# Graph 1's first GNN layer in side buffers beside graph 0's second, with new orders before and behind the loop

## The chip, the core and the metric

One core of a Trainium2 chip runs the kernel. TensorE (PE) multiplies and transposes into eight PSUM banks; VectorE (DVE), ScalarE (ACT) and GpSimd (POOL) work on the results; SyncE (SP) issues the DMAs. Each engine works through its own list of instructions in order and waits on semaphores for the others. The metric is the device time of one execution in microseconds (us), the median of several runs. PE's loads of weights are shown as PEld.

## What is computed

32 graphs of 256 nodes with 384 features, each with an adjacency matrix of 256 x 256. Per graph:

```python
h = relu(layernorm(x))
for l in range(2):                                  # GNN layers
    u = masks(h @ (h @ W_left[l].T).T, h @ (h @ W_right[l].T).T) / sqrt(384)
    d = exp(u) * adj
    ctx = (d / (d.sum(2) + 1e-10)) @ (h @ W_lin[l].T + b_lin[l])
    h = relu((ctx - mean) / (std + 1e-3) * ln_a[l] + ln_b[l])
x = x + h
c = relu(layernorm(x))
q, k, v = c @ Wq.T, c @ Wk.T, c @ Wv.T + bv         # 12 heads of 32
p = softmax(q @ k.T * 384 ** -0.5 + 2 * adj)        # rows of zeros give 0
x = x + (p @ v) @ Wo.T + bo
```

## The kernel before

Every graph goes through steps, and each engine has a hand-searched list of steps, written as `(graph, step, ...)` in the tables before the loop (`TENSOR_FIRST`, `SCALAR_FIRST`, `VECTOR_FIRST`, `GPSIMD_FIRST`, `SYNC_FIRST`), as `(graphs behind, step, ...)` in those of the loop (`..._ORDER`, graphs 4 to 30) and as `(graphs from the end, step, ...)` in those behind it (`..._LAST`). In the loop four graphs are in work at once at different stages.

Products in full precision are made of three passes: an operand is split into a rounded high part (ACT) and the rest (DVE or POOL), as `hT_hi` and `hT_lo`. The steps of GNN layer l, with part s:

- T (l, s): PE transposes the nodes' features; ACT writes `hT_hi`, DVE `hT_lo` (line 792).
- G (l, c), c = 0 to 2: the left and right products; ACT writes `g_hi`, DVE `g_lo`.
- H (l, s): the linear product; DVE adds the bias, ACT writes `h_lin_hi` (HH), POOL `h_lin_lo` (HL).
- U (l, s): the attention scores; DVE applies the mask, ACT takes exp (E), POOL multiplies by the adjacency (E), ACT writes `att_hi` (EH), POOL `att_lo` (EL, line 636).
- X (l, s): attention times `h_lin` on PE (line 1067); DVE takes the statistics (lines 799 to 807), POOL the root; N (l, s) on DVE normalizes (lines 814 to 820) and, in layer 1, adds the residual (line 828).

Then CLa (statistics of the second pre-norm, line 782), CNORM (line 856), CT (transposes, split in DVE's line 792 too), QK and V (projections; SP spreads q and k over `qk_stack` by DMA), S (scores; DVE line 930), A, R and RS (row maxima, reciprocal, row scale), EX (exp on ACT), SC (scaling; on ACT, in the last graph on POOL, line 656), P (transposes), O and Y (outputs). W (k) splits weight k: SP loads it into one of three rooms (`weight_room`, `prob_t`, `prob`), ACT writes `w_hi`, DVE `w_lo` (line 836). LNXa, LNXp, LNXb are the first pre-norm. `ldx`, `ldan`, `ldat`, `ldres`, `ldac` are SP's loads of x, of the adjacency (plain and transposed), of the residual and of the attention's adjacency.

There is one set of GNN buffers (`hT`, `g`, `h_lin`, `att`, `z`, ...). So ACT's T of the next layer or graph waits until U of the one before is read (`layer_before`, lines 485 to 487 and in ACT's T), and DVE's H until X is through. In the loop this costs nothing visible, since the steps of other graphs lie between. Before the loop, graph 0 has no other graph beside it.

`WARM_FIRST` and `WARM_LAST` name the places in PE's lists where matmuls with no result of use (fillers, line 1010) stand: `index: (bank, count)`. One filler is two records in the trace. Lines 1025, 1074, 1100, 1110 and 1122 are PE's T, CT, S, P and O; line 981 is every other product.

## Time and profile before

| | us |
|---|---|
| median of 3 runs (1838.68 to 1841.07) | 1839.91 |
| the profiled execution | 1839.17 |
| its span, first to last instruction | 1837.5 |
| PE busy in the span | 1813.0 (99%) |
| DVE busy | 1633.5 (89%) |
| ACT busy | 1315.3 (72%) |
| POOL busy | 584.4 (32%) |

The loop's first PE step starts at 157.4 us of the span and the list behind the loop at 1660.0. PE's busy time contains the fillers, and its matmuls overlap: one record's time is longer than its distance from the next. So PE's steps are measured here from start to start.

### The profile page before, as it was taken

The page shows a single profiled execution, that of the slowest core. Times are in us where ns is not written, and L with a number is a line of the kernel's source. Part 1 is how long each engine was busy: PE and PEld are TensorE (multiplying, and loading weights), DVE is VectorE, ACT ScalarE, POOL GpSimd, SP SyncE. Part 2 cuts the span into 40 slices and gives each one's busy share as a digit, 9 for nine tenths or more (in the row PEclk, how much of TensorE's full clock was granted, in tenths as well). Part 3 has the DMA queues.
Part 4 walks back from the last instruction along what each step waited for, and adds up shares of the span by engine and source line. Part 5 has one row for each costly group of instructions (what it writes and reads, how often), then busy time and mean ns, then how long its engine had stood idle before and what let it go on. Part 6 is the DMA issues. An engine that isn't in the chain of part 4 may idle for free.

```text
span 1837.5 us, 47661 instructions
## 1 busy us (share of the span) xinstructions
PE 1813.0 (99%) x13982; PEld 1722.9 (94%) x13982; DVE 1633.5 (89%) x5290; ACT 1315.3 (72%) x3731; POOL 584.4 (32%) x865
## 2 busy tenths in 40 slices
PE   8999999999999999999999999999999999999997
PEld 8999999999999999999999999999999999999986
DVE  6899899999899999899998899998999998998985
ACT  4377776787677777777777767776777877777875
POOL 2333223233222333323332322332323332323315
PEclk9999999999999999999999999999999999999999
DMA  5222332222332222332232322223322223322222
GB/s 212 70 78 89 102 111 81 87 83 83 111 111 74 87 90 83 111 104 73 76 104 88 111 95 82 74 87 107 111 74 94 83 83 111 111 69 85 80 76 93
DMA packets 146013, 171.64 MB, mean 93 GB/s; under 512 B 9392, under 2 KB 132272, under 8 KB 145840
## 3 DMA queue, kind: packets, MB, share of 16 engines
q1 hardware_dynamic: 145968, 171.09, 28.5%
q8 instruction: 22, 0.36, 0.1%
q14 instruction: 23, 0.19, 0.0%
HBM read 57.80 MB, written 12.58 MB: 38 GB/s over the span
## 4 chain that ended last, share of the span: by engine, by line
PE 94%; DVE 3%; POOL 1%; issue 1%; ACT 1%; DMA 0%; POOLq 0%; SPq 0%; DVEq 0%; ACTq 0%
PE ps_bank L981 65%; PE ps_bank L1110 9%; PE ps_bank L1067 7%; PE ps_bank L1122 5%; PE ps_bank L1100 5%; PE ps_bank L1025 2%; PE ps_bank L1074 1%; POOL prob L656 1%; DVE neg_t L930 0%; DMA prob_t<-in_w 0%; DVE any_t L938 0%; PE ps_bank L1010 0%; DVE z L820 0%; ACT prob L738 0%; POOL att_lo L636 0%
## 5 line engine op out<-in xcount | busy, mean ns | idle before, releaser
L747 ACT ACTIVATE prob<-prob,row_scale 128x256 f32<-128x256 f32 x744 | 333.5, 503 | 148.7 <-DVE row_scale L951 148.5
L738 ACT ACTIVATE prob<-neg_t,neg_max 128x256 f32<-128x256 f32 x768 | 382.8, 502 | 66.6 <-PE ps_bank L1110 33.2
L930 DVE CUSTOM_DVE_ANT_0 neg_t<-ps_bank,adj_c 128x256 f32<-128x256 f32 x768 | 292.4, 419 | 52.8 <-PE ps_bank L1100 41.1
L758 ACT ACTIVATE prob_t<-ps_bank 128x512 f32<-128x512 f32 x384 | 225.0, 596 | 96.4 <-PE ps_bank L1110 88.0
L938 DVE TENSOR_REDUCE any_t<-neg_t 128x2 f32<-128x512 f32 x384 | 259.0, 675 | 0.3 <-issue 0.2
L1110 PE MATMUL ps_bank<-ident,prob 128*128 128x128 f32 x1536 | 218.3, 274 | 7.5 <-POOL prob L656 6.1
L641 POOL TENSOR_TENSOR h_lin_lo<-h_lin,h_lin_hi 128x384 fp32r<-128x384 f32 x128 | 121.1, 947 | 259.0 <-ACT h_lin_hi L711 259.0
L1110 PEld LDWEIGHTS ps_bank<-ident,prob 128*128 128x128 f32 x1536 | 180.1, 142 | 17.1 <-issue 10.6
L698 ACT ACTIVATE g_hi<-ps_bank 128x512 fp32r<-128x512 f32 x192 | 114.2, 595 | 94.2 <-PE ps_bank L981 94.2
L981 PE MATMUL ps_bank<-hT_hi,w_hi_left 128*128 128x256 f32 x576 | 167.5, 291 | 3.6 <-DVE hT_lo L792 3.1
L981 PE MATMUL ps_bank<-hT_hi,w_lo_left 128*128 128x256 f32 x576 | 161.1, 280 | 0.0
L981 PE MATMUL ps_bank<-hT_lo,w_hi_right 128*128 128x256 f32 x576 | 161.0, 279 | 0.0
L981 PE MATMUL ps_bank<-hT_hi,w_hi_right 128*128 128x256 f32 x576 | 160.9, 279 | 0.0
L981 PE MATMUL ps_bank<-hT_hi,w_lo_right 128*128 128x256 f32 x576 | 160.8, 279 | 0.0
L981 PE MATMUL ps_bank<-hT_lo,w_hi_left 128*128 128x256 f32 x576 | 160.8, 279 | 0.0
L1100 PE MATMUL ps_bank<-qk_stack 128*128 128x256 f32 x768 | 158.2, 296 | 1.2 <-ACT prob_t L758 0.7
L624 POOL TENSOR_TENSOR acc<-x,vecs 128x384 f32<-128x384 f32 x64 | 67.8, 1080 | 275.2 <-DMA out<-acc 275.2
L738 ACT ACTIVATION_READ_ACCUMULATOR prob<-neg_t,neg_max 128x1 f32 x768 | 147.4, 192 | 0.0
L647 POOL TENSOR_TENSOR std<-mean_var,power 128x1 f32<-128x1 f32 x128 | 70.4, 550 | 232.6 <-DVE mean_var L805 232.6
L865 DVE TENSOR_TENSOR g_lo<-ps_bank,g_hi 128x512 fp32r<-128x512 f32 x192 | 131.1, 684 | 8.0 <-ACT g_hi L698 7.8
L631 POOL TENSOR_TENSOR att<-att,adj_tr 128x256 f32<-128x256 f32 x128 | 94.2, 736 | 132.5 <-ACT att L702 132.5
L981 PE MATMUL ps_bank<-g_hi,hT_hi 128*128 128x384 f32 x384 | 133.7, 348 | 1.6 <-DVE g_lo L865 1.6
(127 smaller groups left out, 5795.7 us busy)
## 6 DMA issues: line engine op xcount, KB each, us to landing
qk_stack<-qk_parts SPq DMA_DIRECT2D x384, 256.0 KB, 2.6
x_in<-in_x SPq DMA_DIRECT2D x32, 384.0 KB, 3.1
x<-in_x SPq DMA_DIRECT2D x32, 384.0 KB, 3.1
out<-acc SPq DMA_DIRECT2D x32, 384.0 KB, 2.5
adj_n<-in_adj SPq DMA_DIRECT2D x32, 256.0 KB, 2.9
adj_tr<-in_adj_t SPq DMA_DIRECT2D x32, 256.0 KB, 2.8
adj_c<-in_adj SPq DMA_DIRECT2D x32, 256.0 KB, 2.8
weight_room<-in_w SPq DMA_DIRECT2D x4, 576.0 KB, 3.8
```

Of the source, the lines that this page charges most:

```text
L641: pool.tensor_tensor(h_lin_lo[:, s, :], h_lin[:, s, :], h_lin_hi[:, s, 0:H].bitcast(F32), ALU.subtract)\
L698: act.activation(g_hi[:, c, :], banks[BANK[step]][:, :], ACT.Copy).then_inc(gnn_hi[l].sem, 1)
L738: ins = act.activation(prob[:, k % PROB_BUFS, i, :], neg_t[:, k % 2, i, :], ACT.Exp, bias=neg_max[:, col:col + 1], scale=-1.0, accum_out=r ...
L747: ins = act.activation(prob[:, k % PROB_BUFS, i, :], prob[:, k % PROB_BUFS, i, :], ACT.Copy, scale=row_scale[:, col:col + 1])
L758: act.activation(prob_t[:, :, 2 * pr:2 * pr + 2, qb * P:(qb + 1) * P], banks[BANK[step]][:, :].rearrange("p (a b m) -> p a b m", a=NB, b=2 ...
L865: dve.tensor_tensor(g_lo[:, c, :], banks[BANK[step]][:, :], g_hi[:, c, :].bitcast(F32), ALU.subtract).then_inc(gnn_free[l].sem, 1)
L930: ins = dve.tensor_tensor_reduce(neg_t[:, k % 2, i, :], banks[BANK[step]][:, i * NODES:(i + 1) * NODES], adj_c[:, qb, :], -2.0, BIG, ALU.a ...
L938: dve.tensor_reduce(any_t[:, 2 * k:2 * k + 2], neg_t[:, k % 2, :, :], AX.X, ALU.max, apply_absolute_value=True).then_inc(any_ready.sem, 1)
L981: ins = pe.matmul(dst, stationary(a, c), moving(b, c), start=i == 0, stop=i == len(terms) - 1)
L1067: ins = pe.matmul(tile[:, 0:cols], att_parts[a][:, j, col:col + P], lin_parts[b][:, j, 0:cols], start=i == 0, stop=i == len(terms) - 1)
L1100: ins = pe.matmul(tile[:, i * NODES:(i + 1) * NODES], qk_stack[:, c % 2, head, 0, col:col + P], qk_stack[:, c % 2, head, 1, :], start=True ...
L1110: ins = pe.transpose(tile[:, col:col + P], prob[:, k % PROB_BUFS, i, b * P:(b + 1) * P], ident[:, :])
```

## The change

Graph 1's layer 0 gets a set of buffers of its own, laid over tensors that graph 0's attention uses only later (`side_gnn`); the rest of the kernel uses the old set. Graph 1 also gets a mask and a transposed adjacency of its own, the latter in `weight_room`. With them graph 1's layer 0 needn't wait for graph 0's layer 1, and its steps stand among those in the new lists before the loop. In return graph 0's CT, QK, V and A (DVE, ACT), P (ACT) and the first two spread DMAs (SP) wait until graph 1's layer 0 has left the shared tensors. The last weight goes to another room. All lists before and behind the loop are new, with the same steps in another order; those of the loop and `BANK` are not touched. Cut to its core:

```diff
 WARM_FIRST = {
-    0: (0, 12), 2: (0, 8), 9: (0, 15), 11: (1, 13), 13: (1, 4), 22: (1, 5),
+    0: (0, 12), 2: (0, 7), 9: (0, 15), 11: (1, 8), 31: (1, 15), 33: (1, 19), 62: (3, 5),
 }
 WARM_LAST = {
-    119: (4, 9), 125: (6, 5), 129: (3, 5), 169: (7, 3),
+    119: (4, 3), 120: (4, 5), 123: (4, 10), 154: (4, 3), 162: (3, 4), 169: (7, 3),
 }
 TENSOR_FIRST = (
-    (0, "U", 0, 0), (0, "U", 0, 1), (0, "X", 0, 0), (0, "X", 0, 1), (0, "T", 1, 0), (0, "T", 1, 1), (0, "G", 1, 0),
-    (0, "G", 1, 1), (0, "G", 1, 2), (0, "H", 1, 0), (0, "H", 1, 1), (0, "U", 1, 0), (0, "U", 1, 1), (1, "T", 0, 0),
-    (1, "T", 0, 1), (1, "G", 0, 0), (0, "X", 1, 0), (0, "X", 1, 1), (1, "G", 0, 1), (1, "G", 0, 2), (1, "H", 0, 0),
-    (1, "H", 0, 1), (1, "U", 0, 0), (0, "CT", 0), (0, "CT", 1), (1, "U", 0, 1), (0, "QK", 0), (0, "QK", 1),
-    (1, "X", 0, 0), (1, "X", 0, 1), (0, "V", 0), (0, "V", 1), (1, "T", 1, 0), (1, "T", 1, 1), (0, "QK", 2),
+    (0, "U", 0, 0), (0, "U", 0, 1), (0, "X", 0, 0), (0, "X", 0, 1), (1, "T", 0, 0), (1, "T", 0, 1), (0, "T", 1, 0),
+    (1, "G", 0, 0), (0, "T", 1, 1), (1, "G", 0, 1), (0, "G", 1, 0), (0, "G", 1, 1), (0, "G", 1, 2), (0, "H", 1, 0),
+    (0, "H", 1, 1), (0, "U", 1, 0), (0, "U", 1, 1), (1, "G", 0, 2), (1, "H", 0, 0), (1, "H", 0, 1), (1, "U", 0, 0),
+    (1, "U", 0, 1), (0, "X", 1, 0), (0, "X", 1, 1), (1, "X", 0, 0), (1, "X", 0, 1), (0, "CT", 0), (0, "CT", 1),
+    (1, "T", 1, 0), (1, "T", 1, 1), (0, "QK", 0), (1, "G", 1, 0), (0, "QK", 1), (1, "G", 1, 1), (0, "V", 0),
...
 TENSOR_LAST = (
-    (2, "O", 0), (2, "S", 8), (2, "S", 9), (2, "P", 5), (2, "S", 10), (2, "P", 6), (2, "P", 7), (2, "S", 11),
-    (1, "CT", 0), (1, "CT", 1), (1, "QK", 0), (2, "P", 8), (2, "O", 1), (2, "P", 9), (1, "QK", 1), (2, "P", 10),
+    (2, "O", 0), (2, "P", 5), (2, "S", 8), (2, "S", 9), (1, "CT", 0), (1, "CT", 1), (2, "P", 6), (2, "P", 7),
+    (2, "S", 10), (2, "S", 11), (1, "QK", 0), (2, "P", 8), (2, "P", 9), (2, "O", 1), (1, "QK", 1), (2, "P", 10),
...
 VECTOR_FIRST = (
-    (0, "CLa"), (1, "G", 0, 1), (1, "G", 0, 2), (0, "CNORM"), (1, "H", 0, 0), (1, "H", 0, 1), (0, "CT", 0),
-    (0, "CT", 1), (1, "U", 0, 0), (1, "U", 0, 1), (2, "LNXa"), (0, "QK", 0), (1, "X", 0, 0), (1, "X", 0, 1),
-    (1, "N", 0, 0), (1, "N", 0, 1), (1, "T", 1, 0), (1, "T", 1, 1), (0, "QK", 1), (0, "V", 0), (0, "V", 1),
+    (0, "G", 0, 1), (1, "LNXa"), (0, "G", 0, 2), (0, "H", 0, 0), (0, "W", 3), (1, "LNXb"), (0, "H", 0, 1),
+    (0, "U", 0, 0), (0, "U", 0, 1), (0, "W", 4), (0, "W", 5), (0, "W", 6), (0, "X", 0, 0), (0, "X", 0, 1),
+    (0, "N", 0, 0), (1, "T", 0, 0), (1, "T", 0, 1), (0, "T", 1, 0), (0, "N", 0, 1), (0, "W", 7), (0, "T", 1, 1),
+    (1, "G", 0, 0), (0, "W", 8), (2, "LNXa"), (0, "G", 1, 0), (0, "G", 1, 1), (0, "G", 1, 2), (1, "G", 0, 1),
+    (0, "H", 1, 0), (0, "H", 1, 1), (0, "U", 1, 0), (0, "U", 1, 1), (1, "G", 0, 2), (1, "H", 0, 0), (2, "LNXb"),
+    (1, "H", 0, 1), (0, "W", 9), (1, "U", 0, 0), (1, "U", 0, 1), (0, "X", 1, 0), (0, "X", 1, 1), (0, "N", 1, 0),
+    (0, "N", 1, 1), (1, "X", 0, 0), (0, "CLa"), (1, "X", 0, 1), (0, "CNORM"), (1, "N", 0, 0), (1, "N", 0, 1),
+    (0, "CT", 0), (0, "CT", 1), (1, "T", 1, 0), (1, "T", 1, 1), (0, "QK", 0), (0, "QK", 1), (0, "V", 0),
...
 VECTOR_LAST = (
-    (1, "N", 1, 0), (1, "N", 1, 1), (2, "R", 7), (2, "RS", 6), (2, "RS", 7), (1, "CLa"), (2, "S", 8), (2, "S", 9),
-    (1, "CNORM"), (2, "A", 8), (2, "S", 10), (1, "CT", 0), (1, "CT", 1), (2, "R", 8), (2, "RS", 8), (2, "A", 9),
+    (1, "N", 1, 1), (2, "RS", 6), (1, "CLa"), (2, "S", 8), (2, "R", 7), (2, "RS", 7), (1, "CNORM"), (2, "A", 8),
+    (2, "S", 9), (1, "CT", 0), (2, "R", 8), (1, "CT", 1), (2, "RS", 8), (2, "R", 9), (2, "A", 9), (2, "RS", 9),
...
 SYNC_FIRST = (
-    (0, "ldx"), (0, "W", 0), (0, "W", 1), (0, "W", 2), (0, "ldan"), (0, "ldat"), (0, "VEC"), (0, "W", 3),
-    (0, "W", 4), (1, "ldan"), (0, "ldres"), (0, "W", 5), (1, "ldx"), (0, "W", 6), (0, "W", 7), (0, "ldac"),
-    (0, "W", 8), (0, "W", 9), (1, "ldat"), (2, "ldx"), (0, "stack", 0), (1, "ldres"), (0, "stack", 1),
+    (0, "ldx"), (0, "W", 0), (0, "W", 1), (0, "W", 2), (0, "ldan"), (0, "ldat"), (0, "VEC"), (1, "ldx"),
+    (0, "W", 3), (1, "ldan"), (0, "W", 4), (0, "W", 5), (0, "W", 6), (0, "W", 7), (2, "ldx"), (0, "W", 8),
+    (1, "ldat"), (0, "ldres"), (0, "W", 9), (0, "stack", 0), (1, "ldres"), (0, "ldac"), (0, "stack", 1),
...
+        side_gnn = Gnn(
+            "_side", (oT_hi[:, :, :], oT_lo[:, :, :]),
+            tuple(qk_stack[:, i, 0:KC, :, :].rearrange("p c a n -> p c (a n)") for i in range(2)),
+            v[:, :, :], blocks_of(qk_parts[:, :, :].rearrange("p a n -> p (a n)"), 0, H + 2),
+            blocks_of(cT_lo[:, :, :].rearrange("p c n -> p (c n)"), 0, H),
+            blocks_of(flat(neg_t), 0, 3 * P), qk_stack[:, 0, KC, :, :], qk_stack[:, 1, KC, :, :],
+            blocks_of(flat(prob_t), KC * H, H))
+        masks = [sb(f"mask{i}", [P, NB, 3 * P]) for i in range(2)]
+        adjs_tr = [sb("adj_tr", [P, NB, NODES])[:, :, :], blocks_of(weight_room[:, :], 0, NODES)]
+
+        def beside(g):
+            return isinstance(g, int) and g == 1
+
+        def gnn(g, l):
+            return side_gnn if beside(g) and l == 0 else main_gnn
...
+        room_of = [k % len(room) for k in range(len(WEIGHTS) - 1)] + [1]
...
         def layer_before(g, l):
 
+            if beside(g):
+                return (0, 1) if l else (0, 0)
             return (g, 0) if l else (g - 1, 1)
+
+        def waits_for_before(g, l):
+            return not (beside(g) and l == 0)
...
             def load_adj_tr(g):
-                if att_ready[1].due(g, 0):
+                if beside(g):
+
+                    sp.wait_ge(weight_lo, 7)
+                elif att_ready[1].due(g, 0):
...
             def stack_parts(g, c):
+                if isinstance(g, int) and g == 0 and c < 2:
+
+                    sp.wait_ge(gnn_full[0].sem, gnn_full[0].at(1, LAYER_TILES))
...
-                    if gnn_full[m].due(h, last_u):
+                    if waits_for_before(g, l) and gnn_full[m].due(h, last_u):
                         act.wait_ge(gnn_full[m].sem, gnn_full[m].at(h, last_u))
...
                 elif kind == "QK":
                     c = step[1]
+                    if isinstance(g, int) and g == 0 and c == 0:
+
+                        act.wait_ge(gnn_full[0].sem, gnn_full[0].at(1, LAYER_TILES))
...
                 elif kind == "P":
+                    if isinstance(g, int) and g == 0 and k == 0:
+
+                        act.wait_ge(gnn_full[1].sem, gnn_full[1].at(1, tile_index("T", NB)))
...
                 elif kind == "CT":
                     s = step[1]
+                    if isinstance(g, int) and g == 0 and s == 0:
+
+                        dve.wait_ge(gnn_full[0].sem, gnn_full[0].at(1, LAYER_TILES))
...
```

DVE's V (0) and A (0) of graph 0 get the same wait as CT (0). GpSimd sets one more constant at the start, and the other engines wait for a count of 6 instead of 5.

## Rows read from the trace of the kernel before

**Rows 1.** The page: its head, and a group (mean ns behind the bar).

```profile
span 1837.5 us, 47661 instructions
...
L930 DVE CUSTOM_DVE_ANT_0 neg_t<-ps_bank,adj_c 128x256 f32<-128x256 f32 x768 | 292.4, 419 | 52.8 <-PE ps_bank L1100 41.1
```

**Rows 2.** Stretches: length, each engine's busy us (instructions), PE clock, DMA share, GB/s.

```profile
30.00:40.00 10.00, 9.02 (x58) 8.65 (x59) 6.92 (x18) 2.14 (x3) 2.27 (x4) 0.83 0.35 125
...
120.00:140.00 20.00, 19.93 (x162) 18.05 (x161) 19.11 (x61) 14.37 (x43) 6.49 (x9) 1.00 0.20 67
...
1776.00:1790.00 14.00, 11.10 (x99) 9.78 (x97) 12.56 (x46) 12.15 (x37) 1.75 (x3) 1.00 0.23 77
```

**Rows 3.** PE's timeline before the loop: start, us, engine, line, work [idle before <-releaser].

```profile
24.10 3.51 PE L1010 MATMUL ps_bank<-ident 128*128 128x128 f32 x30
...
30.54 1.01 PE L1067 MATMUL ps_bank<-h_lin_hi,att_lo 128*128 128x386 f32 x2 [2.11 <-POOL att_lo L636]
...
33.27 3.39 PE L1010 MATMUL ps_bank<-ident 128*128 128x128 f32 x26
...
38.85 0.36 PE L981 MATMUL ps_bank<-hT_hi,w_hi_left 128*128 128x256 f32 x1 [0.39 <-issue]
...
51.57 0.82 PE L1025 MATMUL ps_bank<-ident,x_in 128*128 128x128 f32 x6
...
54.47 0.36 PE L981 MATMUL ps_bank<-hT_hi,w_hi_left 128*128 128x256 f32 x1 [0.96 <-DVE hT_lo L792]
...
78.25 0.44 PE L981 MATMUL ps_bank<-w_hi_v,cT_hi 128*128 128x384 f32 x1 [0.58 <-DVE z L807]
```

**Rows 4.** DVE's timeline before the loop.

```profile
26.74 1.35 DVE L836 TENSOR_TENSOR w_lo_right<-prob_t,w_hi_right 128x1152 fp32r<-128x1152 f32 x1
28.01 1.89 DVE L836 TENSOR_TENSOR w_lo_lin<-prob,w_hi_lin 128x1152 fp32r<-128x1152 f32 x1
...
37.62 1.13 DVE L792 SCALAR_TENSOR_TENSOR hT_lo<-ps_bank,hT_hi 128x384 fp32r<-128x384 f32 x2 [0.71 <-ACT hT_hi L693]
...
58.09 0.56 DVE L799 BATCH_NORM_STATS2 stats<-ps_bank 128x6 f32<-128x384 f32 x1
...
59.53 0.55 DVE L799 BATCH_NORM_STATS2 stats<-ps_bank 128x6 f32<-128x384 f32 x1
...
60.99 0.15 DVE L814 SCALAR_TENSOR_TENSOR rstd<-std,eps_sum 128x1 f32<-128x1 f32 x1
...
64.29 1.02 DVE L782 BATCH_NORM_STATS2 c_stats<-x 128x6 f32<-128x384 f32 x2
...
65.75 1.28 DVE L865 TENSOR_TENSOR g_lo<-ps_bank,g_hi 128x512 fp32r<-128x512 f32 x2
66.95 0.86 DVE L856 TENSOR_SCALAR c_norm<-x,c_mv,c_rstd 128x384 f32<-128x384 f32 x2
...
69.89 1.02 DVE L792 SCALAR_TENSOR_TENSOR cT_lo<-ps_bank,cT_hi 128x384 fp32r<-128x384 f32 x2 [1.15 <-ACT cT_hi L718]
...
79.56 0.15 DVE L814 SCALAR_TENSOR_TENSOR rstd<-std,eps_sum 128x1 f32<-128x1 f32 x1
...
80.48 0.15 DVE L814 SCALAR_TENSOR_TENSOR rstd<-std,eps_sum 128x1 f32<-128x1 f32 x1
```

**Rows 5.** The chain that ended last, merged pieces: start, us, what.

```profile
121.64 2.12 PE ps_bank L981 x18
...
127.40 2.13 PE ps_bank L1067 x12
```

**Rows 6.** POOL's timeline before the loop.

```profile
26.74 3.74 POOL L636 TENSOR_TENSOR att_lo<-att,att_hi 128x256 fp32r<-128x256 f32 x2
...
102.13 1.44 POOL L636 TENSOR_TENSOR att_lo<-att,att_hi 128x256 fp32r<-128x256 f32 x2 [0.56 <-ACT att_hi L707]
```

**Rows 7.** POOL's timeline in the last graph.

```profile
1813.36 1.82 POOL L656 TENSOR_SCALAR prob<-prob,row_scale 128x256 f32<-128x256 f32 x2 [0.59 <-DVE row_scale L951]
1816.00 10.87 POOL L656 TENSOR_SCALAR prob<-prob,row_scale 128x256 f32<-128x256 f32 x12 [0.82 <-DVE row_scale L951]
```

157 lines of the change are left out of this document (94 added, 63 removed), and 290 rows, old and new, of tables (GPSIMD_FIRST, GPSIMD_LAST, SCALAR_FIRST, SCALAR_LAST).

## Prediction

> **What bounds the kernel now.** I read the page first: a span of 1837.5 us [rows 1], with TensorE (PE) busy in nearly all of it. The same PE work has to be done after the change, so I only ask where PE has none to do; the views for that are the table by stretches and PE's own timeline. The loop (graphs 4 to 30) keeps its orders, banks and instructions. What can move lies before it and behind it.
>
> Before the loop PE's timeline shows graph 0 alone on the chip. Its X steps wait 2.11 us for GpSimd's `att_lo` [rows 3]. At 33.27 they are through; fillers follow, and the first product of layer 1 starts at 38.85: 5.6 us with only two T steps in it (two take 0.82 us with their tail, at 51.57, so about 0.3 each). From 52.2 to 54.47 stand fillers and a wait again, though graph 1 is there by then. At 78.25 comes a short wait of 0.58 us [rows 3]. The reader is to see that fillers are lost time as an idle stretch is: 30 records, which are 15 fillers, from 24.10 to 27.5, so 0.226 us each.
>
> From 80 us on PE is full, but VectorE (DVE) nearly is as well: 19.11 of 20 us from 120 to 140 [rows 2]. So DVE is the engine to watch in whatever the change moves.
>
> **What the change does to the start.** I follow PE's new list and put under each step the work of the engine that releases it.
>
> *To the end of X (0,0,1) at 33.3* little differs: 12, 7 (8 before) and 15 fillers, the same loads of the first weights. DVE runs three weight splits in front of X (W4, W5, W6) where it ran two and a pre-norm. I put 0 here; the other end is in the second rival.
>
> *The gap at 33.3 shrinks.* Before, DVE ran N00, N01 and two T splits, and PE started at 38.85. Now the side buffers let T of graph 1 pass when N00 is done: one N less (0.92 us, 79.56 to 80.48) and none of the 0.71 us in which DVE waited for ScalarE's `hT_hi` [rows 4]. 38.85 - 0.92 - 0.71 = 37.2 for G (1,0,0): 1.6 us saved. The gap at 52.2 goes too, 2.2 us.
>
> *PE then runs without a hole.* G, H and U of a layer take 12.7 us (38.85 to 51.57 [rows 3]). Here are two layers and one T, so X (0,1,0) starts at 37.2 + 25.4 + 0.3 = 62.9. Two X take 2.13 us [rows 5]; the first is through at about 64.2 (1.06 us, and 0.2 us for `att_lo`).
>
> *Here the new hole opens.* What could fill the wait behind X (0,1) has been used up: layer 0 of graph 1 stands at the same stage as layer 1 of graph 0. QK0 of graph 0, the next long product, waits in DVE's new list behind this chain [rows 4]: X10 and X11 of graph 0 (58.09 to 59.53 for one: 1.44, so 2.88 us), N10 and N11 with the residual (60.99 to 64.29: 3.30), X00 of graph 1 (1.44), the second pre-norm's statistics (64.29 to 65.75: 1.46), X01 of graph 1 (1.44), the normalization (0.86), N00 and N01 of graph 1 (1.84) and two splits of cT (1.02). The sum is 14.2 us, so QK0 starts at 64.2 + 14.2 = 78.4. Meanwhile PE has three X, two CT and two T: 3.2 + 4 x 0.3 = 4.4 us. The other 9.8 us are holes. Fillers stand in them (15 before X00, 19 before CT: 7.7 us) and cost nothing as long as they fit.
>
> *The balance* is read at 78.25, where PE starts V in the old trace [rows 3]. The old order has finished QK0 and QK1 of graph 0 there, 2.12 us each [rows 5]; the new one, at 78.4, neither, but it has T (1,1,0) and T (1,1,1) done, 0.6 us. The rest is equal. So the new order owes 4.24 - 0.6 + 0.15 = 3.8 us. The same count by holes: from 33.27 to 78.25 the old PE loses 45.0 us less 35.7 of work (two layers 25.4, four X 4.26, two QK 4.24, six short steps 1.8), 9.3; the new one 45.1 less 32.1 (no QK, eight short steps), 13.0.
>
> *Behind QK0* I put 0, between -3.8 and +1.1. For a gain: DVE has done 7.0 us more by then (the pre-norm of graph 2, 1.46 + 0.86; X and N of graph 1, 2.88 + 1.84). Against it: five fillers more before X (1,1,0), 1.1 us. PE was busy for 19.93 of 20 us from 120 to 140 [rows 2], which leaves little to win back; that row is the nearest, so 0.
>
> *Added waits.* ScalarE's QK0, DVE's CT0, V0 and A0 and SyncE's spread DMAs of graph 0 now wait for X01 of graph 1 on PE, as side buffers lie in `qk_stack`, `v`, `neg_t`, `cT_lo` and `prob_t`. X01 is through over 5 us before QK0 by the chain above, and CT0 stands behind N01 of graph 1 on DVE in any case: 0. Were X01 late, DVE's whole list would stand behind CT0. ScalarE's P0 waits for T (1,1,1), which stands ahead of QK0 on PE: 0. On SyncE the load of W8, `adj_tr` of graph 1 and the residual now stand behind the load of graph 2's x, which waits for T (1,0,1) at about 36; ScalarE's G (0,1,0) stands behind W8. PE has four G queued there (8.5 us) ahead of the step that needs that split: 0, and beyond this cover as much as W8 is late. One memset and one count more before the start: nothing that a row here shows.
>
> **The end** has new orders of the same steps and no side buffers. DVE normalizes graph 31 ahead of one score step that stood before it (2 x 0.42 us [rows 1]), so QK0 comes 0.8 us earlier; V1 ahead of S0 and a row scale behind a later reciprocal give about as much back. Then GpSimd's 12 scale steps of 1.82 us set the pace, with 0.59 and 0.82 us of waits among them [rows 7]. I put 0, between -8.6 (first rival) and +2.
>
> **The sum.** The profiled execution took 1839.17 us (the span and 1.7 around it), 0.7 under the median of 1839.91. 1839.17 + 3.8 (start) + 0 (behind QK0) + 0 (end) = **1843.0**, 3.1 over the median. About 0.2%, 3.7 us, is what this measurement tells from no change: 1836.2 to 1843.6 is no change.
>
> **Rivals.** *First, faster: the end wins more than the start loses.* From 1776 to 1790 PE is busy for 11.10 of 14 us [rows 2], 19 fillers (4.3 us) included: 7.2 us are lost in front of QK0 of the last graph. The new list puts CT of graph 31 ahead of P6, P7, S10 and S11. If all of the loss went and GpSimd's waits (1.4 us) too, 1843.0 - 8.6 = 1834.4; with four fifths of it 1836. For it: the normalization does move forward. Against it: 18 fillers stand there in the new list, and the chain X, N, pre-norm, CT on DVE is no shorter. It decides if QK0 of graph 31 starts over 6 us earlier, counted from the loop's end.
>
> *Second, slower: the weight splits hold GpSimd.* Two `att_lo` took 3.74 us beside two weight splits, and 1.44 alone [rows 6]; the second split itself took 1.89 us instead of 1.35 [rows 4]. So each split costs GpSimd 1.15 us. Now a third lies before X (0,0), and W9 lies before the U steps of graph 1 with GpSimd's `h_lin_lo` and `att_lo` beside it. Both spots feed X, and X starts the 14.2 us chain: 2 x 1.15 = 2.3, 1845.3. It decides if GpSimd still has an operation to do when the third split starts. The clock can fall in that stretch as well: after the idle 2.11 us the old trace was granted 0.83 on the mean from 30 to 40 [rows 2, 3], so 3.4 of 10 us at 1.2 GHz instead of 2.4. Once more in the new hole it costs at most 1.7 us: 1847.0.
> The Trainium skill (SBUF — State Buffer, section "SBUF: two separate sides") says that VectorE and GpSimd share a port pair which one operation locks for its whole length, VectorE's with two SBUF inputs among them. The trace agrees (3.74 against 1.44 us). By that rule each extra split holds GpSimd for its own full length, an estimate of 2 x 1.35 us: 1845.7 instead of 1845.3.
>
> *Third, no change: the debt is paid back.* DVE is busy for 95.6% of the stretch from 120 to 140 [rows 2]. If PE is held up by DVE from QK0 to the loop, the 7.0 us that DVE has done earlier let PE catch up on all 3.8 us: 1839.2. Against it: PE is hardly idle there. It decides if the old PE loses 3.8 us or more between 78 and the loop.
>
> **How the numbers follow.** The forecast, with 1840.5 to 1845 as its own range: 0.35. The first rival 0.25, of which 0.20 lies under 1836.2. The second 0.25, all above 1843.6. The third 0.15. No change: 0.22 of the forecast, 0.05 of the first rival, the third, 0.42. Slower: 0.13 of the forecast and the second, 0.38. Faster: 0.20. The range goes from inside the first rival to the end of the second, 1835 to 1847; about 0.1 is left out on either side.
>
> **What would show it.** Right: G (1,0,0) starts near 37; PE runs without a hole to about 63; then come ten us of holes and fillers to QK0 near 78, with DVE busy throughout; the loop starts 3 to 4 us later. Wrong: QK0 of graph 0 before 75, or a loop that starts no later than in the old trace (the chain is shorter, or the debt is paid back); X (0,0,1) through well after 33.3 (second rival); start and loop as forecast but not the time (the end).

## The result, and the profile after

The change makes the kernel slower: 1857.69 us (median of 4 runs, 1856.41 to 1860.1) against 1839.3 us of the kernel before beside it (4 runs), a ratio of 1.0102 with a 95% interval of 1.009 to 1.0114. That is 18 us, and I had forecast 3.8. The profiled execution of after took 1860.1 us, 20.9 more than before's.

The page of after, its head and the group that answers to [rows 1]:

```profile
span 1858.4 us, 47781 instructions
...
L1008 DVE CUSTOM_DVE_ANT_0 neg_t<-ps_bank,adj_c 128x256 f32<-128x256 f32 x768 | 292.7, 418 | 55.1 <-PE ps_bank L1181 38.2
```

Stretches of after (columns as in [rows 2]). The last one is the end's stretch, which lies some 19 us later than before:

```profile
10.00:20.00 10.00, 8.72 (x58) 8.70 (x59) 6.13 (x10) 3.24 (x6) 2.28 (x6) 0.83 0.97 341
...
30.00:40.00 10.00, 7.62 (x33) 7.33 (x34) 6.39 (x13) 0.13 (x1) 4.41 (x4) 0.66 0.19 59
80.00:84.00 4.00, 1.79 (x13) 1.18 (x13) 3.86 (x9) 0.98 (x2) 2.80 (x4) 0.99 0.01 2
84.00:88.00 4.00, 3.81 (x19) 3.06 (x18) 2.54 (x5) 0.98 (x2) 0.00 (x0) 0.58 0.00 0
120.00:140.00 20.00, 20.00 (x168) 18.42 (x167) 18.32 (x60) 16.02 (x48) 6.58 (x13) 1.00 0.01 4
1795.00:1809.00 14.00, 12.14 (x106) 10.38 (x104) 12.38 (x47) 11.56 (x36) 1.51 (x3) 1.00 0.22 76
```

PE's timeline of after, which answers to [rows 3]. L1088 are fillers, L1148 X, L1155 CT, L1107 T, L1059 the other products:

```profile
25.64 3.51 PE L1088 MATMUL ps_bank<-ident 128*128 128x128 f32 x30
30.27 0.60 PE L1148 MATMUL ps_bank<-h_lin_hi,att_hi 128*128 128x386 f32 x2 [1.12 <-ACT att_hi L764]
...
33.34 1.01 PE L1148 MATMUL ps_bank<-h_lin_hi,att_lo 128*128 128x386 f32 x2 [2.12 <-POOL att_lo L687]
...
36.07 3.62 PE L1088 MATMUL ps_bank<-ident 128*128 128x128 f32 x16
...
41.74 0.35 PE L1059 MATMUL ps_bank<-oT_hi,w_hi_left 128*128 128x256 f32 x1 [1.07 <-DVE oT_lo L856]
...
67.01 0.52 PE L1148 MATMUL ps_bank<-h_lin_hi,att_hi 128*128 128x386 f32 x2
...
69.73 3.51 PE L1088 MATMUL ps_bank<-ident 128*128 128x128 f32 x30
...
74.62 0.96 PE L1148 MATMUL ps_bank<-qk_parts,qk_stack 128*128 128x386 f32 x4 [0.67 <-POOL qk_stack L687]
...
76.13 4.41 PE L1088 MATMUL ps_bank<-ident 128*128 128x128 f32 x38
...
82.00 0.55 PE L1155 MATMUL ps_bank<-ident,c_norm 128*128 128x128 f32 x3 [0.54 <-DVE c_norm L921]
83.81 1.80 PE L1107 MATMUL ps_bank<-ident,prob_t 128*128 128x128 f32 x6 [1.26 <-DVE prob_t L885]
...
85.67 0.55 PE L1059 MATMUL ps_bank<-cT_hi,w_hi_q 128*128 128x256 f32 x1
```

The reader sees the shape that I forecast: a start of layer 0 of graph 1 at 41.74 in place of 54.47 [rows 3], no hole up to X (0,1,0) at 67.01, and then a hole full of fillers and waits up to QK0 at 85.67. Each of its pieces but one is longer than forecast. In this table each column after the first is the length from the event before it, in us, worked out from the starts of PE's steps in the traces; "rest" runs from the last of 27 iterations to the last Y product.

| | X (0,0,1) through | to G (1,0,0) | to X (0,1,0) | to QK0 | to the loop | loop begins | 27 iterations | rest |
|---|---|---|---|---|---|---|---|---|
| forecast | 33.3 | 3.9 | 25.7 | 15.5 | 82.8 | 161.2 | 1502.7 | 173.8 |
| after | 36.28 | 5.46 | 25.27 | 18.66 | 85.77 | 171.44 | 1507.0 | 176.0 |
| after less forecast | +3.0 | +1.6 | -0.4 | +3.2 | +3.0 | +10.2 | +4.3 | +2.2 |

The kernel before has 157.44, 1502.7 and 173.8 in the last three columns. So of the 20.9 us of the profiled executions 14.0 lie in the start (3.8 forecast, 10.2 not), 4.3 in the loop, whose code and tables the change doesn't touch, and about 2.2 at the end. The loop's share is steady: each iteration takes 55.813 us instead of 55.655.

### The profile page after: what moved, and what is told of

It is laid out like the page before. It is cut to its first block, busy times and chain, and to the rows that moved or that the text cites. A ratio compares the mean times of both kernels' runs of the same rounds, so it can differ in the third digit from the quotient of the medians.

```text
span 1858.4 us, 47781 instructions
## 1 busy us (share of the span) xinstructions
PE 1828.3 (98%) x14042; PEld 1737.1 (93%) x14042; DVE 1639.0 (88%) x5290; ACT 1313.0 (71%) x3731; POOL 587.7 (32%) x866
## 4 chain that ended last, share of the span: by engine, by line
PE 93%; DVE 3%; issue 1%; POOL 1%; ACT 1%; DMA 0%; POOLq 0%; DVEq 0%; SPq 0%; ACTq 0%
PE ps_bank L1059 64%; PE ps_bank L1191 9%; PE ps_bank L1148 7%; PE ps_bank L1203 5%; PE ps_bank L1181 5%; PE ps_bank L1107 2%; PE ps_bank L1155 1%; DVE neg_t L1008 1%; POOL prob L709 1%; DMA prob_t<-in_w 0%; ACT prob L799 0%; PE ps_bank L1088 0%; POOL att_lo L687 0%; DVE any_t L1016 0%; DVE x_in L910 0%
## 5 line engine op out<-in xcount | busy, mean ns | idle before, releaser
L1059 PE MATMUL ps_bank<-hT_hi,w_hi_left 128*128 128x256 f32 x567 | 164.1, 289 | 2.0 <-DVE hT_lo L856 1.9
L1059 PE MATMUL ps_bank<-hT_hi,w_hi_right 128*128 128x256 f32 x567 | 158.7, 280 | 0.0
L1059 PE MATMUL ps_bank<-hT_hi,w_lo_right 128*128 128x256 f32 x567 | 158.6, 280 | 0.0
L1059 PE MATMUL ps_bank<-hT_lo,w_hi_right 128*128 128x256 f32 x567 | 158.3, 279 | 0.0
L1059 PE MATMUL ps_bank<-hT_lo,w_hi_left 128*128 128x256 f32 x567 | 158.3, 279 | 0.0
L1059 PE MATMUL ps_bank<-hT_hi,w_lo_left 128*128 128x256 f32 x567 | 158.3, 279 | 0.0
L1059 PE MATMUL ps_bank<-w_hi_lin,hT_hi 128*128 128x384 f32 x378 | 132.5, 351 | 0.0
```

Source lines behind the costliest of these rows:

```text
L1059: ins = pe.matmul(dst, stationary(a, c), moving(b, c), start=i == 0, stop=i == len(terms) - 1)
```

## The experiments

The table gives what all fourteen kernels did; times are medians, ratios those to the kernel before, run beside them, with their 95% interval; the other columns are from the profiles, in us.

| kernel | time | ratio | X (0,0,1) through | G (1,0,0) | X (0,1,0) | QK0 | loop begins | iteration | rest |
|---|---|---|---|---|---|---|---|---|---|
| before | 1839.3 | 1 | 33.48 | 54.47 | 56.65 | 71.09 | 157.44 | 55.655 | 173.8 |
| after | 1857.69 | 1.0102 [1.009, 1.0114] | 36.28 | 41.74 | 67.01 | 85.67 | 171.44 | 55.813 | 176.0 |
| layout_only | 1844.14 | 1.0024 [1.0014, 1.0034] | 33.04 | 54.08 | 56.28 | 70.70 | 157.28 | 55.813 | 175.0 |
| old_places | 1851.67 | 1.0066 [1.0049, 1.0083] | 34.81 | 38.73 | 64.35 | 82.98 | 168.62 | 55.653 | 175.8 |
| shift32 | 1847.04 | 1.0042 [1.0028, 1.0056] | 31.99 | 53.30 | 55.48 | 69.92 | 156.51 | 55.881 | 174.3 |
| aligned64 | 1843.04 | 1.0019 [1.0009, 1.0028] | 32.92 | 53.96 | 56.15 | 70.62 | 156.84 | 55.790 | 174.0 |
| end_only | 1840.8 | 1.0005 [0.9995, 1.0014] | 31.75 | 53.77 | 55.94 | 70.39 | 156.74 | 55.655 | 176.7 |
| one_filler | 1859.22 | 1.011 [1.0093, 1.0127] | 32.82 | 37.12 | 62.84 | 81.48 | 167.47 | 55.813 | 176.9 |
| norms_behind | 1852.32 | 1.0072 [1.0055, 1.0088] | 33.14 | 37.46 | 63.05 | 79.80 | 167.91 | 55.653 | 176.0 |
| pool_narrow | 1851.67 | 1.0068 [1.0051, 1.0085] | 34.37 | 39.79 | 65.39 | 83.06 | 167.68 | 55.653 | 175.7 |
| splits_late | 1856.49 | 1.0092 [1.0075, 1.0108] | 29.95 | 34.27 | 67.66 | 86.25 | 172.18 | 55.653 | 175.7 |
| replanned | 1844.76 | 1.0027 [1.0016, 1.0037] | 28.39 | 30.41 | 57.00 | 76.15 | 161.68 | 55.653 | 176.2 |
| replanned2 | 1843.83 | 1.003 [1.0019, 1.0041] | 28.55 | 30.58 | 55.41 | 74.54 | 160.11 | 55.653 | 177.4 |
| old_end | 1842.37 | 1.0017 [1.0008, 1.0025] | 28.63 | 30.66 | 55.56 | 74.69 | 160.28 | 55.653 | 174.5 |

### The places of the buffers

*layout_only* is the kernel before, with its buffers declared in the order of the change, so that they lie where the change puts them:

```diff
-        adj_tr = sb("adj_tr", [P, NB, NODES])
-        mask = sb("mask", [P, NB, 3 * P])
-        hT_hi = sb("hT_hi", [P, KC, NODES], F32R)
...
+        weight_room = sb("weight_room", [P, KC * H])
+        hT_hi = sb("hT_hi", [P, KC, NODES], F32R)
...
+        mask1 = sb("mask1", [P, NB, 3 * P])
+        adj_tr = sb("adj_tr", [P, NB, NODES])
```

> The kernel before with its buffers put where the changed kernel has them (the first layer's buffers, their statistics, the mask and the transposed adjacency behind the weight room, two unused side buffers with them), every step and every order as before. In the changed kernel each of the 27 loop iterations takes 55.81 us against 55.65, and the Q/K products carry it (119 to 121 ns from one matmul to the next against 116). Theory A: the places of the buffers do that. Then this kernel's iteration is 55.81 us and its time 1839.3 + 27 x 0.16 = 1843.6 us. Theory B: the start of the changed kernel hands the loop a slower rhythm. Then the iteration here is 55.65 us and the time 1839.3 us.

*old_places* is the opposite: the changed kernel with the old declarations in front, so that the old buffers lie where they lay before.

```diff
+        main_adj_tr = sb("adj_tr", [P, NB, NODES])
+        main_mask = sb("mask0", [P, NB, 3 * P])
+        main_hT_hi = sb("hT_hi", [P, KC, NODES], F32R)
...
-            "", tuple(sb(f"hT_{k}", [P, KC, NODES], F32R)[:, :, :] for k in ("hi", "lo")),
+            "", (main_hT_hi[:, :, :], main_hT_lo[:, :, :]), (main_g_hi[:, :, :], main_g_lo[:, :, :]),
```

> The changed kernel with every buffer that the kernel before has at the place that it has there, and the side statistics and second mask behind them. Theory A (places): iteration 55.65 us, 1857.7 - 4.3 = 1853.4 us, the start as slow as in the changed kernel (loop from 171.4 us). Theory B (rhythm handed over by the start): iteration 55.81 us, 1857.7 us.

The iteration takes 55.813 us with the new places whatever the tables (after, layout_only) and 55.653 with the old ones. layout_only alone costs 1.0024, 4.4 us, close to 27 x 0.16 = 4.3. old_places is 6.0 us faster than after, where 4.3 was expected: its loop also begins 2.8 us earlier, in a profile that kept full clock from 10 to 20 us (see The clock). The loop's loss is in the Q and K products. Here is one group of PE instructions from 200 to 1600 us, first of before, then of after, layout_only and old_places (busy us, mean ns of one behind the bar):

```profile
L981 PE MATMUL ps_bank<-cT_hi,w_hi_q 128*128 128x256 f32 x228 | 63.5, 278 | 0.0
```
```profile
L1059 PE MATMUL ps_bank<-cT_hi,w_hi_q 128*128 128x256 f32 x225 | 63.4, 282 | 0.0
```
```profile
L984 PE MATMUL ps_bank<-cT_hi,w_hi_q 128*128 128x256 f32 x228 | 64.2, 282 | 0.0
```
```profile
L1078 PE MATMUL ps_bank<-cT_hi,w_hi_q 128*128 128x256 f32 x225 | 62.6, 278 | 0.0
```

From start to start these products take 119.8 ns in after and 116.3 before, worked out from all of them in that stretch; an iteration has 54, 0.18 us (the other steps together are 0.02 us faster). By the order and sizes of the tiles in the program `cT_hi` starts at byte 166080 of a partition before, a multiple of 64, and at 122848 in after, 32 bytes off one; `cT_lo` goes with it. *shift32* moves both by 32 bytes in the kernel before, and with them every buffer that is declared behind them; the weights, `hT` and the rest ahead of them stay:

```diff
+        pad = sb("pad", [P, 8])
```

> The kernel before with 32 unused bytes (per partition) ahead of cT_hi, so that it and every buffer behind it start 32 bytes later and nothing else is moved. With the buffers at the changed kernel's places the Q/K products ran at 119.7 ns from one matmul to the next against 116.3 before, and the loop iteration was 55.81 us against 55.65; cT_hi then started 32 bytes off a multiple of 64, which it doesn't in the kernel before. Theory G (the start within 64 bytes decides): the Q/K products go to 119 to 121 ns here too, the iteration to about 55.8 us, the time to about 1843.5 us. Theory H (it is which stretch of the memory the buffers share with others that are in use at the same time): the products stay at 116 to 117 ns, the iteration at 55.65 us and the time at 1839.3 us.

```profile
L982 PE MATMUL ps_bank<-cT_hi,w_hi_q 128*128 128x256 f32 x228 | 64.5, 283 | 0.0
```

The Q and K products take 119.9 ns, the iteration goes to 55.881 us and the time to 1847.04 us (1.0042), above the 1843.5 expected. Of the 0.23 us more an iteration 0.19 are these products; the rest lies in steps whose buffers moved too. *aligned64* pads every tile to a multiple of 64, to see if a gain lies there:

```diff
+            size = 4
+            for n in shape[1:]:
+                size *= n
+            if -(-size // 32) % 2:
+                ctx.enter_context(nc.sbuf_tensor(f"{name}_pad", [P, 8], F32))
```

> The kernel before with 32 unused bytes behind each buffer whose size is an odd multiple of 32, so that every buffer starts at a multiple of 64 bytes (in the kernel before the first layer's node features, the left and right products and the linear part with its ones column start 32 bytes off). Theory G (the start within 64 bytes decides): the left and right products, at 117 ns, come towards the 113 ns that their fastest tenth takes, and the iteration falls by up to 108 x 4 ns = 0.4 us (1828 us). Theory H: the pace and the time stay within 0.3% of before (1834 to 1845 us), either way.

It doesn't. The iteration takes 55.790: the products of `cT` stay near before's pace (116.5 ns), but those of `hT`, which lay 32 bytes off in the kernel before, go from 117 to 118 ns from start to start (median). In layout_only, where `hT` starts at a multiple of 64 too, only those of layer 0 do; those of layer 1 stay at 117. So the Q and K products keep one pace with `cT` at a multiple of 64 (before, old_places, aligned64) and the other with it 32 bytes off (after, layout_only, shift32). For `hT` its start alone doesn't decide, and why any of this is so stays open.

### The end

*end_only* is the kernel before with the changed tables behind the loop.

> The kernel before with the changed kernel's last tables and last fillers, and nothing else of the change. The prediction had the new end at 0 us (1839.3; between 8.6 us faster and 2 us slower). The two traces, read from the end of the loop to the last output product, have it at +0.6 us with the full clock and +2.3 us with a last stretch at half clock (1840 to 1841.6 us). A new end that was good and was spoilt by the new start alone would show here as under 1838 us.

*old_end* is the last kernel of this study (replanned2, below) with the old tables behind the loop. In both the edit is the `..._LAST` tables, as in the change's diff.

> replanned2 with the last tables (the end's order and fillers) of the kernel before in the place of the changed kernel's. replanned2's loop began at 160.11 us, 2.7 later than before, and its stretch from the last iteration's start to the last Y product took 177.4 us, where before's took 173.8 and that of the two kernels with the changed end and an iteration of 55.65 us took 176 to 177.4. Theory J (the changed end costs 2 to 3.5 us on any start): that stretch is 173.5 to 174.5 us, time 1840 to 1841.5 us, ratio to before under 1.0016. Theory K (the end is worth nothing, as the timed runs of the end alone put it, 1.0005; the profiles' differences there are the clock's accidents): that stretch stays over 175.5 us or the time stays at 1843 to 1845 us.

By the times the end alone is worth 1.0005, not to be told from nothing. By the profiles the rest takes 173.8 to 174.5 us with the old tables and the old pace of iterations, and 175.7 to 177.4 with the new ones; old_end is 1.5 us faster than replanned2 by the medians. So in the profiles the changed end costs 1 to 3 us; the times of end_only, from 0.9 us faster to 2.6 slower, neither show that nor rule it out. In after it is two things of about 1 us each. One is GpSimd's chain of scale steps, which ends 167.80 us behind the loop's end and 166.83 before. This is its timeline in the last graph of after, to be held against [rows 7]:

```profile
1826.90 5.46 POOL L709 TENSOR_SCALAR prob<-prob,row_scale 128x256 f32<-128x256 f32 x6 [1.00 <-DVE row_scale L1029]
1833.57 12.63 POOL L709 TENSOR_SCALAR prob<-prob,row_scale 128x256 f32<-128x256 f32 x14 [1.21 <-DVE row_scale L1029]
```

The waits of 0.59 and 0.82 us became 1.00 and 1.21, and the last 14 scale instructions stand in one chain instead of 12. The other is the clock. From its last O step to the end of the last Y product PE needs 6.63 us in after and 5.49 before; the half clock from 1848.6 to 1852.0 falls into it. The stretch of after, then that of before (columns as in [rows 2]):

```profile
1848.00:1854.00 6.00, 6.00 (x39) 5.46 (x32) 0.98 (x2) 0.38 (x1) 0.12 (x1) 0.72 0.00 0
```
```profile
1828.00:1834.00 6.00, 5.31 (x40) 4.33 (x40) 0.98 (x2) 0.67 (x2) 0.79 (x1) 1.00 0.00 0
```

Half clock falls into these last products in eight of the nine profiles with the changed end and in one of the five with the old one (layout_only, 6.65 us); that the changed end brings it about isn't shown. QK0 of graph 31 started 127.65 us behind the loop's end and 128.04 before: 0.4 us earlier, not the 6 of the first rival.

### The clock

In after's profile PE was granted half clock (1.2 GHz) from 32.7 to 39.6 us, the granted 0.66 of the stretch above, during and behind a wait of 2.12 us for `att_lo`. One more stretch of that kind lay at 12.2 to 15.7, behind 1.93 us without a matmul, where before had one filler more (8) and a wait of 1.63. *one_filler* gives that filler back:

```diff
-    0: (0, 12), 2: (0, 7), 9: (0, 15), 11: (1, 8), 31: (1, 15), 33: (1, 19), 62: (3, 5),
+    0: (0, 12), 2: (0, 8), 9: (0, 15), 11: (1, 8), 31: (1, 15), 33: (1, 19), 62: (3, 5),
```

> The changed kernel with 8 instead of 7 fillers ahead of G(0,0,0), as the kernel before has it. In the changed kernel the granted clock is half between 12.2 and 15.6 us, behind 1.93 us without a matmul, and G(0,0,2) ends 1.49 us later than before; the kernel before was 1.63 us without one and kept the clock. Theory C: the missing filler costs the clock; with it G(0,0,2) ends at 18.0 us, the loop starts near 169.9 us and the time is 1856.2 us. Rival: the late low part of the attention on POOL holds X(0,0,0) at 30.3 us whatever PE does before, and the time stays 1857.7 us.

Its profile kept full clock up to 80 us:

```profile
32.66 1.95 PE L1088 MATMUL ps_bank<-ident 128*128 128x128 f32 x16
...
37.12 0.36 PE L1059 MATMUL ps_bank<-oT_hi,w_hi_left 128*128 128x256 f32 x1 [0.75 <-DVE oT_lo L856]
```

The eight fillers behind X (0,0,1) take 1.95 us in place of 3.62, and the loop begins 4.0 us earlier than in after. But its four runs took 1856.63 to 1861.4 us, no less than after's (the profiled one took 1856.63, after's 1860.1), and old_places kept full clock from 10 to 20 us with seven fillers. So the clock of the first 40 us differs from run to run, and the filler doesn't decide it. What does, I leave open.

### The chain from X (0,1) to QK0

*norms_behind* (from here on all kernels have the old places) puts graph 1's N and T behind graph 0's CT and QK0, so that QK0 no longer waits for them:

```diff
 TENSOR_FIRST = (
-    (1, "T", 1, 0), (1, "T", 1, 1), (0, "QK", 0), (1, "G", 1, 0), (0, "QK", 1), (1, "G", 1, 1), (0, "V", 0),
+    (0, "QK", 0), (1, "T", 1, 0), (1, "T", 1, 1), (1, "G", 1, 0), (0, "QK", 1), (1, "G", 1, 1), (0, "V", 0),
...
 VECTOR_FIRST = (
-    (0, "N", 1, 1), (1, "X", 0, 0), (0, "CLa"), (1, "X", 0, 1), (0, "CNORM"), (1, "N", 0, 0), (1, "N", 0, 1),
-    (0, "CT", 0), (0, "CT", 1), (1, "T", 1, 0), (1, "T", 1, 1), (0, "QK", 0), (0, "QK", 1), (0, "V", 0),
+    (0, "N", 1, 1), (1, "X", 0, 0), (0, "CLa"), (1, "X", 0, 1), (0, "CNORM"), (0, "CT", 0), (0, "CT", 1),
+    (1, "N", 0, 0), (1, "N", 0, 1), (1, "T", 1, 0), (1, "T", 1, 1), (0, "QK", 0), (0, "QK", 1), (0, "V", 0),
```

> The changed kernel at the old places (the run before this one took 1851.7 us, its QK0 started at 82.98 us and its loop at 168.6 us), with the second graph's N(1,0,0) and N(1,0,1) behind CT0 and CT1 on DVE, and its T(1,1,0) and T(1,1,1) behind QK0 on PE and ACT. In the changed kernel the two N stand ahead of CT0 on DVE and take 81.87 to 84.59 us, 2.7 us. Theory D (the queue on DVE sets the end): QK0 starts 2.7 us earlier, the loop starts 2.7 us earlier, 1849.0 us. Theory E (the lack of work for PE sets it): QK0 starts some 2 us earlier, but G(1,1,0), which was the only work to stand behind QK0, comes as much later; the hole moves behind QK0 and the loop starts within 1 us of 168.6: 1851.7 us.

PE's timeline shows that QK0 comes earlier (16.75 us behind X (0,1,0), 18.63 in old_places), and then the next product waits instead:

```profile
79.80 0.35 PE L1076 MATMUL ps_bank<-cT_hi,w_hi_q 128*128 128x256 f32 x1 [1.26 <-DVE cT_lo L873]
...
85.61 0.36 PE L1076 MATMUL ps_bank<-hT_hi,w_hi_left 128*128 128x256 f32 x1 [1.32 <-DVE hT_lo L873]
```

The loop begins 0.7 us earlier, and the time is that of old_places. So in this stretch PE lacks work, as the second theory has it; that DVE serves the other claimant first made no difference to the time.

*pool_narrow* cuts GpSimd's share in graph 1's layer 0 (the `w` columns of four instructions; one memset is added):

```diff
-                    pool.tensor_tensor(b.att_lo[:, j, :], b.att[:, j, 0:NODES],
+                    w = 8 if beside(g) and l == 0 else NODES
+                    pool.tensor_tensor(b.att_lo[:, j, 0:w], b.att[:, j, 0:w],
```

> The changed kernel at the old places; the second graph's first layer has its multiplication by the adjacency and its low attention part on POOL (four instructions) done over 8 of 256 columns, the rest of that work is left out. Beside these four, DVE's N(0,1,0) and N(0,1,1) took 2.02 and 2.12 us in the changed kernel; the kernel before had 1.49 and 1.73 for them. Theory F (DVE and POOL hold each other up): both N come back to 1.5 us each, QK0 starts about 1 us earlier than at 82.98, and X(1,0,0) of the second graph isn't held by POOL. Rival: N stays above 1.9 us, since the waits on its own small results make it long; QK0 at 82.98. In both cases the time changes by no more than 1.5 us (1850 to 1852 us).

DVE's residual of N (0,1,0) and the first small step of N (0,1,1), then graph 0's normalization and the first small step of graph 1's N (1,0,0), first in after and then in pool_narrow:

```profile
73.01 0.97 DVE L893 SCALAR_TENSOR_TENSOR x<-z,x 128x384 f32<-128x384 f32 x1
73.91 0.67 DVE L879 SCALAR_TENSOR_TENSOR rstd<-std,eps_sum 128x1 f32<-128x1 f32 x1
...
80.33 1.61 DVE L921 TENSOR_SCALAR c_norm<-x,c_mv,c_rstd 128x384 f32<-128x384 f32 x2
81.87 0.95 DVE L879 SCALAR_TENSOR_TENSOR rstd_side<-std_side,eps_sum_side 128x1 f32<-128x1 f32 x1
```
```profile
71.35 0.56 DVE L915 SCALAR_TENSOR_TENSOR x<-z,x 128x384 f32<-128x384 f32 x1
71.83 0.15 DVE L901 SCALAR_TENSOR_TENSOR rstd<-std,eps_sum 128x1 f32<-128x1 f32 x1
...
77.72 1.62 DVE L943 TENSOR_SCALAR c_norm<-x,c_mv,c_rstd 128x384 f32<-128x384 f32 x2
79.26 0.95 DVE L901 SCALAR_TENSOR_TENSOR rstd_side<-std_side,eps_sum_side 128x1 f32<-128x1 f32 x1
```

Those four GpSimd instructions make DVE's chain 1 us longer: from X (0,1,0) to QK0 17.67 us here, 18.63 in old_places. QK0 itself isn't earlier (83.06), as X (0,1,0) began 1.0 us later, behind 6.8 us at half clock (3.4 in old_places), and the time doesn't show the gain. The last two rows did not shrink. What stands beside them is other work of GpSimd, graph 0's `acc` (x plus the output's bias), as its timeline in after shows:

```profile
72.51 2.06 POOL L687 TENSOR_TENSOR qk_stack<-neg_t,qk_stack 128x256 fp32r<-128x256 f32 x2
...
80.73 2.06 POOL L672 TENSOR_TENSOR acc<-x,vecs 128x384 f32<-128x384 f32 x2
```

In replanned, replanned2 and old_end (below) `acc` starts 4.8 us before the normalization and is through by then; there the normalization takes its 0.86 us again, and the small step behind it 0.15. This is replanned2:

```profile
71.34 0.86 DVE L961 TENSOR_SCALAR c_norm<-x,c_mv,c_rstd 128x384 f32<-128x384 f32 x2
```

*splits_late* moves the splits W4 to W6 on DVE behind X (0,0,*) (and W7 on ACT behind G (1,0,0)):

```diff
 VECTOR_FIRST = (
-    (0, "U", 0, 0), (0, "U", 0, 1), (0, "W", 4), (0, "W", 5), (0, "W", 6), (0, "X", 0, 0), (0, "X", 0, 1),
-    (0, "N", 0, 0), (1, "T", 0, 0), (1, "T", 0, 1), (0, "T", 1, 0), (0, "N", 0, 1), (0, "W", 7), (0, "T", 1, 1),
+    (0, "U", 0, 0), (0, "U", 0, 1), (0, "X", 0, 0), (0, "X", 0, 1), (0, "N", 0, 0), (1, "T", 0, 0), (1, "T", 0, 1),
+    (0, "T", 1, 0), (0, "N", 0, 1), (0, "W", 4), (0, "W", 5), (0, "W", 6), (0, "W", 7), (0, "T", 1, 1),
```

> The changed kernel at the old places, with the three weight splits W4, W5, W6 on DVE moved from ahead of X(0,0,0) to behind N(0,0,1), and W7 on ACT behind G(1,0,0). In the changed kernel they run from 27.08 to 32.70 us; beside them POOL's attention product and two low parts take 1.83, 1.84 and 1.83 us, against 0.74 us in the loop. Theory F (DVE and POOL hold each other up): POOL's three take 0.74 us each, X(0,0,0) is through 2 to 3 us earlier than at 32.9 us in the run at the old places, G(1,0,0) starts at 35 to 36.5 instead of 38.7 us; the splits come due again before G(0,1,0), and the time stays within 2 us of 1851.7. Rival: POOL is slow there for another reason, its three stay at 1.8 us and X(0,0,0) where it was.

The first and the last of the three splits on DVE in after (1.87 for the one between):

```profile
27.08 2.02 DVE L901 TENSOR_TENSOR w_lo_right<-prob_t,w_hi_right 128x1152 fp32r<-128x1152 f32 x1
...
30.81 1.88 DVE L901 TENSOR_TENSOR w_lo_q<-weight_room,w_hi_q 128x1152 fp32r<-128x1152 f32 x1
```

GpSimd's timeline beside them, and then that of splits_late:

```profile
26.27 0.73 POOL L680 TENSOR_TENSOR att<-att,adj_tr 128x256 f32<-128x256 f32 x1 [2.39 <-ACT att L758]
...
27.84 1.83 POOL L680 TENSOR_TENSOR att<-att,adj_tr 128x256 f32<-128x256 f32 x1
29.64 3.64 POOL L687 TENSOR_TENSOR att_lo<-att,att_hi 128x256 fp32r<-128x256 f32 x2
```
```profile
25.98 0.73 POOL L698 TENSOR_TENSOR att<-att,adj_tr 128x256 f32<-128x256 f32 x1
26.66 1.56 POOL L705 TENSOR_TENSOR att_lo<-att,att_hi 128x256 fp32r<-128x256 f32 x2
```

Two multiplications and two `att_lo` that took 6.20 us take some 3.0, and X (0,0,1) is through at 29.95 instead of 34.81 (33.14 in norms_behind, which like this run kept full clock there). Yet the kernel is 4.8 us slower than old_places, where I had expected it within 2. The splits now stand between N (0,0,1) and the split of T (0,1,1), and PE waits there:

```profile
44.17 0.55 PE L1077 MATMUL ps_bank<-hT_hi,w_hi_left 128*128 128x256 f32 x1 [5.13 <-issue]
```

That is layer 1's first product of graph 0, behind 5.13 us of nothing and at half clock (42.6 to 49.4).

### Another order

If the start's loss comes from the order, another order has to win it back. In the changed kernel the counters of a layer are shared by all graphs in order, so that graph 1's layer 0 follows graph 0's in every step. *replanned* gives that layer counters of its own and puts the first tables into an order that uses it:

```diff
+        class Lane(Count):
+            side = None
...
+            def part(self, g):
+                return self.side if self.side and beside(g) else self
...
 TENSOR_FIRST = (
-    (0, "U", 0, 0), (0, "U", 0, 1), (0, "X", 0, 0), (0, "X", 0, 1), (1, "T", 0, 0), (1, "T", 0, 1), (0, "T", 1, 0),
-    (1, "G", 0, 0), (0, "T", 1, 1), (1, "G", 0, 1), (0, "G", 1, 0), (0, "G", 1, 1), (0, "G", 1, 2), (0, "H", 1, 0),
+    (0, "U", 0, 0), (0, "U", 0, 1), (1, "T", 0, 0), (1, "T", 0, 1), (0, "X", 0, 0), (0, "X", 0, 1), (1, "G", 0, 0),
+    (0, "T", 1, 0), (0, "T", 1, 1), (1, "G", 0, 1), (1, "G", 0, 2), (0, "G", 1, 0), (0, "G", 1, 1), (0, "G", 1, 2),
+    (0, "H", 1, 0), (0, "H", 1, 1), (0, "U", 1, 0), (0, "U", 1, 1), (1, "H", 0, 0), (1, "H", 0, 1), (0, "X", 1, 0),
+    (0, "X", 1, 1), (1, "U", 0, 0), (1, "U", 0, 1), (1, "X", 0, 0), (1, "X", 0, 1), (0, "CT", 0), (0, "CT", 1),
+    (0, "QK", 0), (0, "QK", 1), (0, "V", 0), (1, "T", 1, 0), (1, "T", 1, 1), (0, "V", 1), (1, "G", 1, 0),
```

> The changed kernel with its buffers at the old places, and two further edits: the layer that the second graph runs in the side buffers gets semaphores of its own (before, each layer's counters are shared by all graphs in order, so the second graph's first layer can't pass the first graph's in any step), and the first tables are put in another order that uses this: transposes T(1,0,*) ahead of X(0,0,0), G(1,0,0) split from G(1,0,1) by T(0,1,*), H, U and X of graph 1's layer 0 spread over the first graph's second layer and projections; seven lots of fillers. Theory H (the loss of the start comes from holes of the order that the shared counters force, so that another order can close them): the largest hole behind E(0,0,0) shrinks from about 8 us to under 3 us, the loop begins at 156 to 159 us (157.4 before, 168.6 at the old places), period 55.65, time 1837 to 1842 us. Theory I (whatever the order, graph 1's layer in the start meets VectorE and GpSimd at their fullest, and what one hole wins the next one takes): loop begins at 165 to 169 us, time 1846 to 1852 us.

By the ratios it wins 7 of the 12 us of old_places, in between the two theories; counters, order and fillers changed together, so what each is worth isn't shown. A new loss came from SP's queue; ACT's timeline shows it:

```profile
33.24 1.16 ACT L777 ACTIVATE w_hi_right<-prob_t 128x1152 fp32r<-128x1152 f32 x1 [5.72 <-DMA prob_t<-in_w]
```

By its tile that is the split of W4 (weights are counted from 0); the text below calls it W5. Both loads stood behind the blocked one. *replanned2* mends that, with 4 fillers more:

```diff
 SYNC_FIRST = (
-    (0, "ldx"), (0, "W", 0), (0, "W", 1), (0, "W", 2), (0, "ldan"), (1, "ldx"), (0, "ldat"), (0, "VEC"), (0, "ldres"),
-    (0, "W", 3), (2, "ldx"), (0, "ldac"), (0, "W", 4), (0, "W", 5), (0, "W", 6), (0, "W", 7), (0, "W", 8),
+    (0, "ldx"), (0, "W", 0), (0, "W", 1), (0, "W", 2), (0, "ldan"), (1, "ldx"), (0, "ldat"), (0, "VEC"), (0, "W", 3),
+    (0, "W", 4), (0, "W", 5), (2, "ldx"), (0, "ldac"), (0, "ldres"), (0, "W", 6), (0, "W", 7), (0, "W", 8),
```

> replanned with one mend and one lot of fillers: in its start the load of W5 stood on SP's queue behind the load of x for the third graph, which waited until 25.42 us for x_in to come free; ACT's split of W5 waited for that load until 33.24, hT_hi(1,1) stood behind the split, and TensorE lost 1.99 us ahead of G(1,0,1) and ran its next 18 products at half clock (35.4 to 39.2, at 215 ns a step where 113 is usual, 1.8 us). Here W4 and W5 stand ahead of that load, and 4 fillers ahead of G(1,0,1). Theory H (the start's loss is a matter of the order): those 3.8 us go, loop begins at 157.5 to 159 us, time 1839 to 1842 us, within 0.2% of before. Theory I (the loss comes due at a later place): loop begins at 161 us or later, time 1843 to 1846 us.

The loop begins 1.6 us earlier, not 3.8; the time is the same within the intervals. With the old end (old_end) the kernel is at 1.0017, 3 us slower than before: of the 18 us 15 are back, some 4 of them by the places, but no version here beats the kernel before. Where the last 2.8 us of the start lie, PE's timeline of old_end shows:

```profile
61.01 3.06 PE L1128 MATMUL ps_bank<-ident 128*128 128x128 f32 x26
64.42 0.59 PE L1188 MATMUL ps_bank<-qk_parts,qk_stack 128*128 128x386 f32 x2 [0.35 <-ACT qk_stack L804]
...
67.09 4.18 PE L1128 MATMUL ps_bank<-ident 128*128 128x128 f32 x36
72.10 0.85 PE L1195 MATMUL ps_bank<-ident,c_norm 128*128 128x128 f32 x6 [0.83 <-DVE c_norm L961]
72.79 1.50 PE L1128 MATMUL ps_bank<-ident 128*128 128x128 f32 x12
74.69 0.36 PE L1099 MATMUL ps_bank<-cT_hi,w_hi_q 128*128 128x256 f32 x1 [0.40 <-DVE cT_lo L896]
```

The first hole is nearly gone, and the one between X (0,1) and QK0 stays, with 37 fillers in it. The side buffers lie in `cT_lo`, `qk_stack` and `v`, so X (1,0,*) has to be through before graph 0's CT: the hole can't be filled with what comes behind it. Other places for those buffers weren't tried.

## Why the prediction was wrong

The time (1843.0, range 1835 to 1847) missed 1857.7 by 15 us. That the kernel got slower was half luck: 1843.0 lay within what I had called no change, which had 0.42, and "slower" had 0.38. Point by point:

- *What bounds the kernel.* Right in part. PE's holes set the start. But "the loop keeps its orders, banks and instructions" was taken to mean that it keeps its time. The term that I hadn't in the sum at all is the place of the buffers that the change moves: 4.3 us in 27 iterations, shown by layout_only, old_places and shift32. No rival named it.
- *To the end of X (0,0,1): 0.* Wrong, +3.0 against the 33.3 of the forecast, +2.8 against before's 33.48. The `att_lo` products of X start at 33.34 in after; at 31.1 to 31.9 in four profiles of the same order that kept full clock at 12 to 16 us (one_filler, old_places, norms_behind, pool_narrow); and at 29.9 to 30.5 in the five with the old start. So 1.5 to 2.2 us are the clock at 12 to 16 us, and some 1 us is the second rival's mechanism at its first place: the third split found GpSimd with work to do, and `att<-att,adj_tr` went from 0.73 to 1.83 us. I had priced 1.15 us for a split, and that was the right size; the sum has 0 there, and gives no reason for it. In splits_late these products start at 28.33, so the three splits together hold X by some 3 us.
- *The gap at 33.3: 1.6 us saved.* Right where the clock held (one_filler: 37.12, forecast 37.2, though X was through 0.5 us earlier and the gap as much longer). In after the fillers at half clock took 1.7 us more.
- *PE without a hole to 62.9.* Right: 25.27 us for a forecast 25.7, and 62.84 in one_filler.
- *The new hole, 15.5 us.* The mechanism was right, the term was mis-sized: 18.66 us. The durations that I added up were those of DVE with hardly any work of GpSimd beside it. In after DVE works without a pause of over 0.1 us from 65.5 to QK0, so its timeline gives the 3.2 us step by step. 0.7 us: it came to X (0,1,0) 2.04 us behind that step's start on PE, for 1.3 in the forecast, since W9's split and graph 1's mask steps stood in front. 0.7: N10 and N11 took 3.98 us for 3.30, with GpSimd's `att_lo` of graph 1 beside them (0.97 for 0.56, 0.67 for 0.15); pool_narrow, without that work, has 3.04. 1.5: the normalization and graph 1's N took 1.54 and 2.63 us for 0.86 and 1.84, with GpSimd's `acc` beside them (1.61 for 0.86, 0.95 for 0.15); they keep these lengths in pool_narrow, where `acc` stays, and lose them where it ran earlier. The last 0.2 lie between the split of `cT_lo` and QK0. The wait of 0.67 us for `att_lo` in X (1,0,0) cost nothing, since DVE was not ready for that step.
- *Fillers in the hole cost nothing.* They fit, but the waits around them, 80 to 84, were followed by half clock from 83.9 to 87.3 (granted 0.58 from 84 to 88). PE had T and the first products of QK0 then, and 1.6 of the 3.4 us lie behind QK0's start, so 0.8 us of the 3.0 below is this. The second rival had the clock for this very place, at 1.7 us at most.
- *Behind QK0: 0, between -3.8 and +1.1.* Wrong, +3.0. Beside the clock there are fillers and a wait in front of X (1,1,0), 2.5 us from 112.62, for which I had 1.1; 0.8 us I can't assign. DVE being 7 us ahead brought PE nothing: PE was busy for 20.00 of 20 us from 120 to 140, and the third rival falls with that.
- *Added waits: 0.* Right for DVE's CT0, which followed graph 1's N01 without a gap; nothing speaks against the others. In replanned, where SP's order was mine, a load behind a blocked load did cost 2 us, so the place to look was right.
- *The end: 0, between -8.6 and +2.* A loss of 2.1 us in after's profile, at the end of the range; the times of end_only leave open how much of it is lasting. The chain X, N, pre-norm, CT is no shorter, as the text against the first rival says: QK0 of graph 31 came 0.4 us earlier. GpSimd's chain of scale steps, with 2.2 us of waits for 1.4, ended 1.0 us later, and the half clock on the last products took 1.1.
- *The port rule* of the Trainium skill (SBUF — State Buffer, section "SBUF: two separate sides") would have GpSimd held for a split's full length. Three splits, which took some 1.9 us each beside GpSimd and 1.35 alone, held four GpSimd operations by 3.2 us in all, 6.20 against 3.0: rather 1.1 us a split, as the row had it.

So the prediction found the new hole and its cause, and fell on six things: a term that the trace of before can't show (the places, 4.3 us), durations taken from quiet stretches for a busy one (some 1 us at X (0,0,1), 2.2 in the hole), DVE's steps ahead of the chain (0.7), more fillers and waits in front of X (1,1,0) (1.4), the half clock, which I had as a rival only (some 4 us at the start of the profiled execution, 1.5, 1.7 and 0.8, and 1.1 at its end), and GpSimd's scale steps at the end (1.0). All of them have the same sign, and the range took in only one at a time.

## What to carry to other kernels

A change that declares buffers moves the others: look at the loop's time of one iteration first, and keep the old places if they were good, since a shift of `cT` and the buffers behind it by 32 bytes cost 0.4% here (shift32). Work pulled forward into a hole of PE was no gain here, since nothing else was there for the place it came from; count the holes of the whole stretch up to the next steady state, not the one that is closed. Durations for a sum should come from rows with the same neighbours at work: the same DVE step took 0.56 us, or 0.97 with GpSimd at work beside it.

## What the runs showed of the hardware

- The Q and K products ran at 116.3 to 116.5 ns from start to start with `cT` at a multiple of 64 bytes (before, old_places, aligned64) and at 119.8 to 119.9 with it 32 bytes off (after, layout_only, shift32); in shift32 only the buffers from `cT_hi` on had moved, by 32 bytes. For the products of `hT` no such rule came out: at a multiple of 64 they went from 117 to 118 ns in both layers in aligned64, and in layer 0 alone in layout_only.
- GpSimd's 128x256 multiplication took 0.73 us alone and 1.83 beside DVE's splits, which took 1.87 to 2.02 us themselves where 1.35 is usual. DVE's 128x1 step took 0.15, and 0.67 beside GpSimd's `att_lo` and 0.95 beside its `acc`.
- PE was granted half clock from 83.9 to 87.3 us in after, behind 4 us in which it was busy for 1.79, and in one_filler at the same place of the order (80.5 to 83.9). With the same seven fillers ahead of G (0,0,0) it kept full clock from 10 to 20 us in the profile of old_places and was granted 0.83 in that of after.
